# One normalisation per token and 32x32 turns on VectorE in a mixture-of-experts / attention / mixture-of-experts kernel

**Profile.** How to read it: one execution, slowest core, us unless ns; L and a number is a source line. 1 busy time by engine, 2 the same in 40 slices (tenths; PEclk the granted TensorE clock), 3 DMA queues, 4 the chain that set the end, 5 groups by cost and what they waited for, 6 DMA issues and landing times. The chain is left out here.

```text
span 7731.1 us, 125660 instructions
## 1 busy us (share of the span) xinstructions
PE 7304.1 (94%) x37330; PEld 5874.6 (76%) x37331; DVE 4056.8 (52%) x8745; ACT 2613.1 (34%) x5067; POOL 920.0 (12%) x1354
## 2 busy tenths in 40 slices
PE   5899999999999999699999799997999999999998
PEld 2677777777777777588888677776888888888886
DVE  8444444444444444466666322224666565666665
ACT  0343433433434444244444322222222232223222
POOL 0111111111111111000000000001222222222221
PEclk9999999999999999899999899998999999999999
DMA  4465655555565565211111222224444444445443
GB/s 157 154 192 171 194 182 179 182 171 179 187 188 179 184 187 180 89 52 49 49 49 41 107 114 114 114 101 173 170 161 170 166 167 160 168 163 182 170 164 110
DMA packets 283650, 1134.21 MB, mean 147 GB/s; under 512 B 26689, under 2 KB 27201, under 8 KB 266944
## 3 DMA queue, kind: packets, MB, share of 16 engines
q1 hardware_dynamic: 168784, 738.53, 26.3%
q0 software_dynamic: 95904, 343.98, 15.8%
q10 hardware_dynamic: 18896, 50.86, 1.7%
HBM read 731.14 MB, written 424.15 MB: 149 GB/s over the span
## 5 line engine op out<-in xcount | busy, mean ns | idle before, releaser
L75 PE MATMUL m_ps_u<-m_w_hi,m_x_hi 128*128 128x512 f32 x2112 | 890.8, 422 | 9.6 <-issue 9.6
L75 PE MATMUL m_ps_g<-m_w_hi,m_x_hi 128*128 128x512 f32 x2112 | 877.2, 415 | 14.5 <-DVE m_x_lo L1154 10.8
L75 PE MATMUL m_ps_o<-m_w_hi,m_m_hi 128*128 128x512 f32 x2112 | 855.7, 405 | 3.4 <-issue 2.0
L76 PE MATMUL m_ps_u<-m_w_lo,m_x_hi 128*128 128x512 f32 x2112 | 846.8, 401 | 0.0
L77 PE MATMUL m_ps_u<-m_w_hi,m_x_lo 128*128 128x512 f32 x2112 | 845.8, 400 | 0.0
L77 PE MATMUL m_ps_g<-m_w_hi,m_x_lo 128*128 128x512 f32 x2112 | 836.7, 396 | 0.0
L76 PE MATMUL m_ps_g<-m_w_lo,m_x_hi 128*128 128x512 f32 x2112 | 835.1, 395 | 0.0
L77 PE MATMUL m_ps_o<-m_w_hi,m_m_lo 128*128 128x512 f32 x2112 | 835.0, 395 | 0.0
L76 PE MATMUL m_ps_o<-m_w_lo,m_m_hi 128*128 128x512 f32 x2112 | 834.4, 395 | 0.0
L611 POOL DMA_INDIRECT after_first_moe<-m_rows,m_target x132 | 211.4, 1601 | 2264.0 <-issue 2252.1
L75 PEld LDWEIGHTS m_ps_u<-m_w_hi,m_x_hi 128*128 128x128 f32 x2112 | 407.3, 193 | 96.2 <-issue 19.2
(11 more groups left out here) (288 smaller groups left out, 13843.8 us busy)
## 6 DMA issues: line engine op xcount, KB each, us to landing
turned_weights<-m_keep SPq DMA_DIRECT2D x384, 512.0 KB, 2.6
m_stage<-turned_weights SPq DMA_DIRECT2D x96, 2048.0 KB, 7.9
m_gate_nat<-n_L_ffn_gate_weight_dram SPq DMA_DIRECT2D x32, 2048.0 KB, 9.3
m_up_nat<-in_L_ffn_up_weight_dram SPq DMA_DIRECT2D x32, 2048.0 KB, 10.2
m_down_nat<-n_L_ffn_down_weight_dram SPq DMA_DIRECT2D x32, 2048.0 KB, 13.1
attention_weights<-s_prob_t ACTq DMA_DIRECT2D x128, 256.0 KB, 2.5
v_prob_t<-attention_weights SPq DMA_DIRECT2D x32, 1024.0 KB, 4.8
s_xt<-after_first_moe SPq DMA_DIRECT2D x32, 512.0 KB, 3.5
```

Source lines behind the costliest of these rows:

```text
L75: nc.tensor.matmul(out, x_hi, w_hi, start=start, stop=False)
L76: nc.tensor.matmul(out, x_hi, w_lo, start=False, stop=False)
```

**Starting point.**

| | before |
|---|---|
| median of three runs | 7731.46 us (7724.66 to 7731.7) |
| profiled execution, its time and its span | 7732.86 us, 7731.1 us |
| TensorE matmul busy | 7304.1 us (94%) |
| VectorE busy | 4056.8 us (52%) |
| ScalarE busy | 2613.1 us (34%) |
| GpSimd busy | 920.0 us (12%) |
| granted TensorE clock, mean | 0.976 |
| first expert stage, first product to last | about 222 to 3165 us |
| second expert stage | about 5300 to 7700 us |

**Reference program.**

```python
# x: (2, 2048, 1024) float32; 32 experts of width 512, 4 picks per token; 16 heads of 64
x = x + 0.5 * ffn(layernorm(x), gate_weight, up_weight, down_weight, topk_idx, topk_weight)
x = x + attention(layernorm(x), wq, wk, wv, wo, inv_freq)   # softmax over the heads of one token
x = x + 0.5 * ffn(layernorm(x), gate_weight, up_weight, down_weight, topk_idx, topk_weight)

def ffn(h, gate_weight, up_weight, down_weight, topk_idx, topk_weight):
    # rows sorted by expert, then per expert:
    g, u = rows @ gate_weight[e].T, rows @ up_weight[e].T      # (n_e, 512)
    o = (silu(g) * u) @ down_weight[e].T                       # (n_e, 1024)
    # weighted by topk_weight and added to the token's row
```

**Change tried.** x is normalised once per token: the routing phase loads 32 tiles of x, takes sums and sums of squares on ScalarE and the root on GpSimd, scales on ScalarE, and stores `normal_input`. The values pass normalises its result and stores `normal_after_attention`, in place of a second copy of the result. A gather then reads quarter rows: partition `q*32+a` gets quarter-row indices such that a 32x32 turn on VectorE of each block gives the transposed tile. The weights are loaded with quarter rows too (four DMAs for a matrix, with runs of 1 KB, of 512 bytes for down) into one buffer `nat`, are turned on VectorE into `stage` and stored from there. `first_moe` and `second_moe` become one function.

```diff
+    def moe(self, name, normal, sums, first):
+                def load_nat(sp, e, q):
+                    w = (self.gate, self.up, self.down)[q][bass.ds(e, 1)].rearrange("o (b a) c -> (o a) b c", a=SQ)
+                    for c in range(QU):
+                        sp.dma_start(nat[c * SQ:(c + 1) * SQ, :].rearrange("p (b c) -> p b c", c=run[q]),
+                                     w[:, :, c * run[q]:(c + 1) * run[q]]).then_inc(nat_in[q], 16)
...
+                    def pass_on(e, q, more=True):            # SyncE
+                        self.hold(sp, turned_w, e * 3 * DB + (q + 1) * DB)
+                        if more:
+                            load_nat(sp, e if q < 2 else e + 1, (q + 1) % 3)
+                        sp.dma_start(part(e, q), flat(q)).then_inc(kept[q], 16)
...
+                    for w in range(QU):                      # GpSimd, gather
+                        nc.gpsimd.indirect_dma_start(
+                            xg[:, w, :], None, quarters,
+                            bass.IndirectOffsetOnAxis(ap=tok[t.par][:, w:w + 1], axis=0)).then_inc(xg_in[w], 16)
...
-                def turn_gu(e, b, t=None):                   # TensorE
-                    for q in range(IB):
-                        mm = nc.tensor.transpose(bank_gu(b)[:, q * P:(q + 1) * P],
-                                                 nat[:, q, b % DB * P:(b % DB + 1) * P], self.ident[:])
-                def turn_x(t, first=False):
-                    for k in range(DB):
-                        mm = nc.tensor.transpose(ps_x[:, k, :], xg[t.par][:, k * P:(k + 1) * P], self.ident[:])
...
+                def turn_w(e, q):                            # VectorE
+                    self.hold(dve, nat_in[q], e * (QU * 16) + QU * 16)
+                    if not (isinstance(e, int) and e == 0):
+                        self.hold(dve, kept[q], e * 16)
+                        self.hold(dve, wlo_dn if q == 2 else wlo_gu, e * (DN if q == 2 else GU))
+                    for b in range(DB):
...
+                        nc.vector.transpose(stage[q][:, b, :].rearrange("p (i a) -> p i a", a=SQ), src).then_inc(turned_w, 1)
+                def turn_x(n):
+                    for w in range(QU):
+                        self.hold(dve, xg_in[w], n * 16 + 16)
...
+                    nc.vector.transpose(xt[:].rearrange("p k (w a) -> p k w a", w=QU),
+                                        xg[:].rearrange("p w (k c) -> p k w c", k=DB)).then_inc(xt_done, 1)
...
+                    def turn_gate_early():
...
+                            when(dve, e_prev < E - 1,
+                                 lambda: when(dve, e_cur < E, lambda: None, lambda: turn_w(e_prev + 1, 0)))
+                    def turn_rest(e):
+                        when(dve, e_next < E, lambda: turn_w(e, 2), lambda: [turn_w(e, 1), turn_w(e, 2)])
+                    def same_expert():
+                        dve.sem_inc(down_w_ready, 1)
...
+                            when(dve, e_prev < E - 1, lambda: turn_rest(e_prev + 1))
...
+                    x_parts(t.n + 1, 1 - t.par)
+                    when(dve, e_next < E, start)
...
+                    nc.vector.tensor_tensor(mid[:].rearrange("p (k q c) -> p q k c", q=QU, k=IB), cut(silu), cut(ps_u),
+                                            ALU.mult).then_inc(mid_done, 1)
+                    turn_x(t.n + 2)
+                    when(dve, e_next < E, lambda: lo_gu(e_next, range(DB, GU)), turn_gate_early if first else None)
...
+                    when(dve, e_cur < E, new_expert, same_expert)
...
@@ values_pass
-                    for a in x2_tiles:
-                        sp.dma_start(row(a, n), res[:]).then_inc(x2_stored, 16)
+                    sp.dma_start(row(x2_tiles, n), res[:]).then_inc(x2_stored, 16)
+                    sp.wait_ge(norm_out.done, n + 1)
+                    sp.dma_start(row(n2_tiles, n), rn[:]).then_inc(x2_stored, 16)
...
+                    norm_out.vector(dve, n, res[:], rn[:])
```

More of the change, by code:

```diff
@@ L34 @@
 AC = NA // P
-TILES = (NA + E + E * (P - 1)) // P
+MOST = (NA + E + E * (P - 1)) // P
+GROUP = 8
+GROUPS = -(-(MOST - 2) // GROUP)
+TILES = 3 + GROUPS * GROUP + 3
+QU = 4
+SQ = P // QU
 NOWHERE = TILES * P
@@ L274, in _ @@
                 load_ahead(sp)
+                for i in range(RING):
+                    sp.dma_start(xb[i][:], x_rows[i]).then_inc(xb_in[i], 16)
+                for i in range(NT):
+                    sp.wait_ge(ln_done, i + 1)
+                    sp.dma_start(n_rows[i], xb[i % RING][:]).then_inc(xb_out[i % RING], 16)
+                    back = i - 2
+                    if back >= 0 and back + RING < NT:
+                        sp.wait_ge(xb_out[back % RING], (back // RING + 1) * 16)
+                        sp.dma_start(xb[back % RING][:], x_rows[back + RING]).then_inc(xb_in[back % RING], 16)
+                fill_ahead(sp)
+                for b in range(RING):
+                    sp.wait_ge(xb_out[b], ((NT - 1 - b) // RING + 1) * 16)
             @block.scalar
@@ L486, in first_moe @@
[L486 to L499, removed]
@@ L501, in first_moe, with fill @@
-            self.routing(load_first, fill)
+            stage = [sb(f"stage{q}", [P, DB, BANK]) for q in range(3)]
+            turned = lambda e: (self.turned[e] if isinstance(e, int) else
+                                self.turned[bass.ds(e, 1)].rearrange("o p w -> (o p) w"))
+            part = lambda e, q: turned(e)[:, q * DB * BANK:(q + 1) * DB * BANK]
+            flat = lambda q: stage[q][:].rearrange("p b w -> p (b w)")
+            if first:
+                nat = sb("nat", [P, DB * BANK])
+                nat_in = self.sems(ctx, name, "nat_in0", "nat_in1", "nat_in2")
+                kept = self.sems(ctx, name, "kept0", "kept1", "kept2")
+                turned_w, filled = self.sems(ctx, name, "turned_w", "filled")
+                run = (D // QU, D // QU, I // QU)
+                def load_nat(sp, e, q):
[3 more added lines that the diff above has]
+                                     w[:, :, c * run[q]:(c + 1) * run[q]]).then_inc(nat_in[q], 16)
+                def fill(sp):
+                    x = self.x.rearrange("b s h -> (b s) h")
+                    for q in range(4):
+                        at = slice(q * (N // 4), (q + 1) * (N // 4))
+                        sp.dma_start(sums[at, :], x[at, :]).then_inc(filled, 16)
+                self.routing(lambda sp: load_nat(sp, 0, 0), fill)
+            else:
+                stage_in = self.sems(ctx, name, "stage_in0", "stage_in1", "stage_in2")
+                base = sb("base", [P, D])
+                base_in, base_set = self.sems(ctx, name, "base_in", "base_set")
@@ L528, in first_moe @@
[L528 to L559, removed]
@@ L923, in second_moe @@
+            xg_in = self.sems(ctx, name, *[f"xg_in{w}" for w in range(QU)])
             stored = self.sems(ctx, name, "stored0", "stored1")
@@ L938, in used_count, with while_used, group @@
             def used_count(eng):
-                return eng.value_load(self.used_tiles[0:1, 0:1], min_val=E, max_val=TILES)
-            def while_used(eng, used, first, last, body, skipped=None):
-                step = lambda t: when(eng, used > t.n - 1, lambda: body(t), (lambda: skipped(t)) if skipped else None)
-                pairs(eng, first, last, step)
+                return eng.value_load(self.used_tiles[0:1, 0:1], min_val=E, max_val=MOST)
+            def while_used(eng, used, body, guarded=True):
+                with eng.Fori(0, GROUPS) as g:
+                    def group():
+                        with eng.Fori(0, GROUP // 2) as j:
+                            for t in (At(g * GROUP + (j * 2 + 3), g * (GROUP // 2) + (j + 1), 1),
+                                      At(g * GROUP + (j * 2 + 4), g * (GROUP // 2) + (j + 2), 0)):
+                                if guarded:
+                                    when(eng, used > t.n - 1, lambda: body(t))
+                                else:
+                                    body(t)
+                    when(eng, used > g * GROUP + 2, group)
+            back = lambda t: At(t.n - 1, t.half if t.par else t.half - 1, 1 - t.par)
+            ahead = lambda t: At(t.n + 1, t.half + t.par, 1 - t.par)
+            is_at = lambda t, *ns: isinstance(t.n, int) and t.n in ns
             block = ctx.enter_context(nc.Block())
@@ L949, in _ @@
             def _(sp):
-                def load(e, first=False):
-                    turned = self.turned[e] if isinstance(e, int) else self.turned[bass.ds(e, 1)].rearrange(
-                        "o p w -> (o p) w")
-                    for q, (sem, value) in enumerate(((wlo_gu, e * GU + (DB - GU)), (wlo_gu, e * GU), (wlo_dn, e * DN))):
-                        if not first:
-                            sp.wait_ge(sem, value)
-                        sp.dma_start(stage[q][:].rearrange("p b w -> p (b w)"),
-                                     turned[:, q * DB * BANK:(q + 1) * DB * BANK]).then_inc(stage_in[q], 16)
```

(197 more changed lines are left out.)

592 lines of the change are left out of this document (164 added, 428 removed).

**Forecast.** TensorE was taken to bound both expert stages. 7731 - 274 (x transposes) - 600 (weight transposes) + 650 (stall) + 100 (values pass) + 20 (routing) = 7627, said as 7640 us; range 7200 to 7900 us, chance 0.58 faster, 0.34 slower.

**Outcome.** New time over old: 1.071, so slower.

The changed kernel takes 8276.06 us (median of four, 8271.75 to 8282.55) against 7728.06 us before (7722.43 to 7731.7): a ratio of 1.071, 95% interval 1.0692 to 1.0729. It is slower by 7.1%, where 7640 us had been forecast. The profiled execution has a span of 8280.8 us.

What follows compares the result with a forecast made beforehand.

Steps and rivals of the forecast that it cites:

- Second expert stage: Second expert stage: without transposes of x a tile takes 17.1 us, not 18.2; 132 tiles give 137 us.
- the gain on TensorE: First expert stage: 19.3 us per change of expert without weight transposes, 600 us over 31, plus 137 us for x.
- the stall: First expert stage: VectorE needs 41.7 us between `mid` products, TensorE can wait 22.7; about 21 us each, 650 us slower.
- its way to the slower side: First expert stage: short rows make both loads 5 us slower each, stall 31 us, 310 us more, kernel 7950 us.
- Values pass: Values pass: normalisation and its store ahead of the attention weights' load cost 3 us for each of 32 tiles, 100 us.
- Start: Routing at the start, with x normalised and the sums filled later: 20 us more.

**Why the prediction was wrong.**

7640 us was forecast and 8276 us measured. The main cause is in the first expert stage: VectorE turns all three weight matrices of the next expert in one tile, from one buffer, and stands in its own queue for two loads, 15.98 and 13.92 us; so `mid`, the product that TensorE needs next, is late, and TensorE stands 29.4 us in the expert read, and 1011.5 us for `mid` in all. With the turns of up and down moved to the third and fourth tile, and the same work, loads and stores, the kernel took 7721 us, which gives back the 548 us by which the change is slower.

**Second expert stage: right.** Predicted was that 132 tiles lose 1.04 us of transposes each, 137 us. Measured: from the end of the values pass to the end of the kernel, 2464.4 us became 2335.6 us, 129 us less, with TensorE busy all of the window from 6000 to 8000 us.

**First expert stage, the gain on TensorE: the right source, too large by 153 us.** Predicted was 737 us off TensorE's path there (600 for the transposes of the weights, 137 for those of x). With the turns spread over three tiles and each turn written as one instruction, the stage goes from 2976 to 2392 us, 584 us less.

**First expert stage, the stall: the right mechanism, and the step that failed is the size of the term "about 21 with the store queued between the loads: 650 us over 31 experts".** In the expert read from the trace four tiles took 104.7 us against 68.7 us at full pace, 36 us over and not 21. The term was too small in five places:
- the two loads took 29.9 us of VectorE's time. The sum had 23.3 us, from the landing times of loads in whole rows of 4 KB and 2 KB, and 2 us for the store: 4.6 us too little. The prediction had slower loads as its way to the slower side, 5 us a load and 310 us in all. That part came so: in a kernel that loads natural rows over all 128 partitions (and so leaves the turned weights in the wrong order), the waits were 10.95 and 10.18 us, and it took 347 us less than the change (7929 us).
- VectorE stood another 2.8 us before the next `x_lo`, for nothing that the profile shows. The sum left this out.
- TensorE had 21.4 us of work (50.8 less 29.4) and not 22.7 us: 1.3 us.
- TensorE came back at the lower clock (granted 0.50): 12 products at 0.43 us and not 0.23 us, 2.3 us each time, 70 us over 31 experts. The sum had no term for it.
- the tile in which the expert changes took 20.8 us between its `mid` and the one before, and not 17.2 us. In the trace ScalarE makes the high part of x (2101.19 us) ahead of those of the weights, VectorE's eight low parts of weights end at 2107.8 us, and only then come the low parts of `mid`.

These are 14.6 us per expert, about 450 us over 31. The stage as a whole was forecast 87 us shorter and came out 493 us longer, a miss of 580 us. With the stage at 2392 us in the kernel with the turns spread and one instruction each, this miss has two parts: what stands between that kernel and the change is 1077 us and not 650 us, 427 us more, and the gain is 584 us and not 737 us, 153 us less.

**A cost that was not seen at all: VectorE fetches its own instructions again.** Its loop over two tiles in the first expert stage grew from 264 to 448 instructions, and the packets of the instruction queue went from 29 to 440, nearly all of them in that stage. A kernel with the turns spread, with 292 instructions in the loop, still had 370 packets, and in the expert read VectorE stood 14 us twice before `x_lo`. With one instruction per turn besides (252 in the loop) it had 32 packets, the two waits were 1.2 and 6.1 us, and the time went from 7721 to 7203 us. With one instruction per turn but the turns left stacked (328 in the loop) there were 371 packets, and the time, 8259 us, was not clearly different from that of the change. The Trainium skill, in "Runtime: NRT & Kernel Launch", section "Instruction fetch mechanics", says that the buffer of most engines holds two blocks of 256 instructions and that a taken branch out of them has to wait for a fetch by DMA. The trace agrees in kind: 440, 371 and 370 packets with loops of 448, 328 and 292 instructions, 29 and 32 with loops of 264 and 252. No run shows the size of the buffer itself. How much of the 8276 us is due to fetches while the turns are stacked was not tried; what the traces show is that the two waits for loads keep their 16 and 14 us with 440 and with 371 packets, and that from the end of the turn of gate to the arrival of up 16.7 us pass also in the kernel with 32 packets (2026.93 to 2043.62 us), where it was 16.6 us with the change.

**Values pass: the right cause, 142 us in place of 100.** Predicted were 3 us a tile, because the load of the attention weights stands behind the new normalisation and its store. TensorE's waits for that load were 100.2 us, and the rest goes with a granted clock of 0.92 in the pass where it was 0.98, for which the sum had no term. With this load put ahead of the store, and nothing else changed, the pass fell from 1108 to 953 us and the kernel to 8120 us.

**Start: 42 us in place of 20.** In the trace the four loads of the first up weights are issued from 195 to 239 us, behind the four copies that fill the sums; that these copies hold them up was not tried. With natural rows the start was 17 us shorter.

**The range.** It ended at 7900 us, though the text itself worked out 7950 us for the slower loads; that way was the likely one and deserved the centre. Even this sum falls 326 us short of the 8276 us.

**What to carry to other kernels.**

Work moved off the bounding engine onto one that runs in order must be placed so that no load it waits for lies in its path: count, in the tile where it lands, the load times beside the work, with the row length and partitions of the new load and not of the old. Put each part of it where its load has had a whole tile to land. And look at the instruction queue's packets after every change of a loop body: here a loop of 292 instructions brought 345 packets and waits of 14 us among the loads of weights, and one of 252 brought 7 packets.

**What the runs showed of the hardware.**

- A wait named "issue" of 14 us on VectorE, behind the turn of up, went to 1.2 us when the packets of the instruction queue went from 370 to 32; a second one, ahead of the tile that turns gate, went from 14 to 6.1 us. So "issue" can be instruction fetch, but not all of it is: waits of up to 6.6 us are left where hardly any packets are.
- With the change, 2 MB of weights came 16.6 us after the turn before them in four DMAs over 32 partitions with runs of 1 KB. In four DMAs over 128 partitions with runs of 4 KB they came 11.6 us after it. A 2 MB store was queued behind both.
- A turn of 128x512 float32 on VectorE took 0.60 us in a row of eight (4.82 us), one instruction of 128x4096 took 4.42 us: the same work in one instruction takes 8% less time, and seven instructions fewer.
- When TensorE started again after 29.4 us of standing, its granted clock was 0.50, the lower of its two levels, and 1.00 some 6 us later; matmuls of 512 columns were 0.43 us apart, then 0.23 us.
